# Norms, root and bias tables of the expert stage moved between the engines of one core

**Trace summary.** The page is one execution under the profiler, slowest core; times in us unless marked ns, Lnnn a source line. Parts: engine busy times, 40 slices in busy tenths (PEclk is TensorE's granted clock), DMA queues, the critical chain, the costliest instruction groups (busy, mean ns, idle before and its releaser), DMA issues. The chain is left out here.

```text
span 795.5 us, 17270 instructions
## 1 busy us (share of the span) xinstructions
PE 714.6 (90%) x5390; PEld 477.9 (60%) x5390; DVE 626.3 (79%) x1557; ACT 526.3 (66%) x952; POOL 504.0 (63%) x761
## 2 busy tenths in 40 slices
PE   5438699999999999999999999999998879699893
PEld 3226466666666666666666666666635657488672
DVE  4844688888888888898889987888895855777786
ACT  5521377777777777777776778767676546557662
POOL 8556656775677567766676787765062658446674
PEclk9859899999999999999999999999999979789997
DMA  6568788877877787778767888767604300033000
GB/s 188 129 199 262 230 243 247 244 225 225 258 225 221 222 261 228 219 225 258 218 201 215 230 248 228 220 197 229 177 1 139 136 1 0 5 107 103 14 14 27
DMA packets 172088, 139.67 MB, mean 176 GB/s; under 512 B 13360, under 2 KB 158448, under 8 KB 172000
## 3 DMA queue, kind: packets, MB, share of 16 engines
q1 hardware_dynamic: 170336, 135.61, 57.5%
q0 software_dynamic: 1088, 2.83, 1.3%
q10 hardware_dynamic: 576, 0.13, 0.1%
HBM read 97.38 MB, written 40.89 MB: 174 GB/s over the span
## 5 line engine op out<-in xcount | busy, mean ns | idle before, releaser
L996 ACT ACTIVATE probs<-tps 128x512 f32<-128x512 f32 x512 | 278.5, 597 | 117.9 <-PE tps L869 97.5
L1097 DVE TENSOR_REDUCE st<-nat 128x1 f32<-128x640 f32 (+1 forms) x256 | 218.3, 853 | 0.0
L1093 DVE CUSTOM_DVE_ANT_0 near<-nat,skew 128x384 f32<-128x384 f32 (+1 forms) x256 | 133.2, 520 | 79.9 <-PE nat L834 51.4
L786 POOL TENSOR_SCALAR fix<-cmask,raw 128x128 f32<-128x128 f32 x248 | 89.0, 380 | 153.3 <-ACT raw L1018 153.3
L821 PE MATMUL nat<-kst,qst 126*128 126x192 bf16 (+7 forms) x1056 | 155.4, 270 | 9.4 <-DMA pskew<-skew_ring 5.6
L790 POOL TENSOR_TENSOR raw<-raw,fix 128x1024 f32<-128x1024 f32 x62 | 146.9, 2370 | 5.2
L862 PE MATMUL tps<-qst,kst 128*128 128x512 bf16 (+3 forms) x512 | 141.8, 306 | 1.8 <-ACT probs L996 1.0
L906 PE MATMUL pv<-probs,vst 128*32 128x512 f32 x1024 | 136.4, 605 | 0.8 <-ACT probs L996 0.8
L1349 POOL TENSOR_TENSOR h_lo<-hf,h_hi 128x512 fp32r<-128x512 f32 x63 | 87.4, 1402 | 67.4 <-ACT hf L1543 67.4
L869 PE MATMUL tps<-ident,near 128*128 128x128 f32 x704 | 129.9, 274 | 0.0
L821 PEld LDWEIGHTS nat<-kst,qst 126*128 126x128 bf16 x1056 | 79.4, 97 | 60.7 <-DVE st L1093 29.6
(11 more groups left out here) (236 smaller groups left out, 1116.0 us busy)
## 6 DMA issues: line engine op xcount, KB each, us to landing
skew_ring<-raw SPq DMA_DIRECT2D x64, 512.0 KB, 4.0
skew<-skew_ring SPq DMA_DIRECT2D x32, 1024.0 KB, 6.1
pskew<-skew_ring SPq DMA_DIRECT2D x64, 512.0 KB, 6.0
probs<-gates_by_expert SPq DMA_DIRECT2D x4, 1536.0 KB, 9.1
kst<-kparts SPq DMA_DIRECT2D x32, 96.0 KB
skew_ring<-zeros SPq DMA_DIRECT2D x1, 2048.0 KB
kst<-kparts SPq DMA_DIRECT2D x32, 64.0 KB
raw<-in_L_ffn_W SPq DMA_DIRECT2D x2, 1024.0 KB, 10.8
```

The costliest lines, as they stand in the source:

```text
L786: last = nc.gpsimd.tensor_scalar(fix[:, t, :], mask[:], r[:, kind, t, col:col + 1], 0.0, ALU.mult, ALU.add)
L996: nc.scalar.activation(probs[:, n, :], tps[n % 2][:], ACT.Exp, scale=SCALE).then_inc(exp_done, 1)
L1093: nc.vector.tensor_tensor_reduce(out=near[u % 2][:, t, x0:x1], in0=nat[t % 2][:, 0:hi - lo], in1=skew[u % 2][:, t, x0:x1], scale=1.0, scal ...
L1097: nc.vector.reduce_max(st[:, t, 1:2], nat[t % 2][:, hi - lo:T], AX_X).then_inc(far_done, 1)
```

**Timings so far.**

| what | before |
|---|---|
| time, median of 3 runs (lowest, highest) | 798.12 us (795.61, 799.41) |
| profiled execution: time, span | 797.62 us, 795.5 us |
| busy, TensorE | 714.6 us, 90% |
| busy, VectorE | 626.3 us, 79% |
| busy, ScalarE | 526.3 us, 66% |
| busy, GpSimd | 504.0 us, 63% |
| mean granted clock of TensorE | 0.956 |

**Reference program.**

```python
x = L0_attn_x                                    # (2, 1024, 128)
x = layernorm(x + attn(x))                       # 16 heads of 8, relative positions, over 1024 keys
# experts, NE = 8, top 2 of 8, hidden 256
gating = softmax(x @ Wg + bg)
h = silu((x @ W1 + b1) * (x @ W3 + b3))
experts = h @ W2 + b2
mixed = sum(gating[top 2] * experts[top 2])
out = layernorm(x + mixed @ Wf + bf)             # layernorm over 128 features, eps 1e-5
```

**Modification.** The eight norms of batch 1's tokens go from GpSimd to ScalarE, with the square root by ScalarE and the reciprocal, and the product with the mean, by VectorE. The final norms of groups 0 to 2 and their roots are made only after the last unit: batch 0's eight tiles on ScalarE, group 2's four on GpSimd. bf is loaded in the prologue and added to batch 0's tokens by GpSimd in an attention slot; for batch 1 it is added tile by tile. b2's rows and Wf are loaded at the end of attention, and b2's table is built before the loop. Batch 1's gates begin four units earlier, with one operation to a unit.

```diff
...
             pool.dma_start(keep["bg"][:], a["L0_ffn_bg"].partition_broadcast(P)).then_inc(keep["w_gate"], 16)
+            pool.dma_start(keep["bf"][:], a["L0_ffn_bf"].partition_broadcast(P)).then_inc(keep["bf_in"], 16)
             head_mask(nc, pool, hmask, masks, 1)
...
     if part == 2:
-        nc.vector.tensor_tensor(t["beats"][:], other, mine, ALU.is_gt)
+        step(nc.vector.tensor_tensor(t["beats"][:], other, mine, ALU.is_gt))
+    if part == 3:
         step(nc.vector.tensor_tensor(t["ties"][:], other, mine, ALU.is_equal))
-    if part == 3:
+    if part == 4:
         lat = t["later"][:].rearrange("p e f -> p (e f)").unsqueeze(1).to_broadcast([P, NT, NE * NE])
         step(nc.vector.tensor_tensor(fl(t["ties"]), fl(t["ties"]), lat, ALU.mult))
+    if part == 5:
         step(nc.vector.tensor_tensor(fl(t["beats"]), fl(t["beats"]), fl(t["ties"]), ALU.add))
-    if part == 4:
+    if part == 6:
+        step(nc.vector.tensor_reduce(t["rank"][:], t["beats"][:], AX_X, ALU.add))
+    if part == 7:
         rank = t["rank"][:]
-        step(nc.vector.tensor_reduce(rank, t["beats"][:], AX_X, ALU.add))
         step(nc.vector.tensor_scalar(rank, rank, 1.5, None, ALU.is_lt))
...
         b0_step, later_set, g0_logit, g0_exp = (sem(n) for n in ("b0_step", "later_set", "g0_logit", "g0_exp"))
-        GATE_AT = {(H + 12, 6): 0, (H + 14, 4): 1, (UNITS, 4): 2, (UNITS, 5): 3, (UNITS, 7): 4}
-        GATE_EXP = (H + 13, 2)
+        GATE_AT = {(H + 12, 6): (0,), (H + 14, 4): (1,), (UNITS, 4): (2, 3), (UNITS, 5): (4, 5), (UNITS, 7): (6, 7)}
+        GATE_EXP, BIAS_AT = (H + 13, 2), H + 14
...
                 sp.dma_start(keep["b1"][:], a["L0_ffn_b1"].rearrange("e (c p) -> p e c", p=P)).then_inc(keep["b_up"], 16)
+            for e in range(NE):
+                sp.dma_start(keep["b2rep"][e * NT:(e + 1) * NT, :], a["L0_ffn_b2"][e].partition_broadcast(NT))\
+                    .then_inc(keep["b2_in"], 16)
+            sp.dma_start(keep["wf"][:], a["L0_ffn_Wf"]).then_inc(keep["wf_in"], 16)
...
                         .then_inc(keep["lo0_done"], 1)
+                if s == BIAS_AT:
+                    pool.wait_ge(p_done, len(PROJ_AT))
+                    pool.wait_ge(keep["bf_in"], 16)
+                    x = keep["xb"][:, 0:NT, :]
+                    nc.gpsimd.tensor_tensor(x, x, keep["bf"][:].unsqueeze(1).to_broadcast([P, NT, D]), ALU.add)\
+                        .then_inc(keep["x1_bf0"], 1)
                 if not unit(u):
...
         STATS_AT, MEANS_AT = {5: 2, 7: 3}, {6: 2, 8: 3}
-        ROOT_AT = 9
-        TOKENS_AT = {17: 2, 21: 3}
-        NORM_M, LOW_M, BIAS_M = 8, {14: 2, 18: 3}, {7: 0, 19: 1}
-        GATES_AT = 23
-        GATE_PARTS = {24: 0, 26: 1, 27: 2, 28: 3, 29: 4}
+        ROOT_AT, NORM_AT = 9, 11
+        TOKENS_AT = {14: 2, 17: 3}
+        LOW_M, BIAS_M = {11: 2, 14: 3}, 16
+        GATES_AT = 19
+        GATE_PARTS = {20: 0, 22: 1, 23: 2, 24: 3, 25: 4, 26: 5, 27: 6, 28: 7}
         FINAL_AT = {32: 0, 40: 1, 55: 2}
         OUT_AT, OUT_STATS_AT, OUT_MEANS_AT = ({n + i: g for n, g in FINAL_AT.items()} for i in (1, 2, 3))
-        ROOTS2_AT = {44: (0, 2), 59: (2, 3)}
-        OUT_M = 46
...
             weights(0)
-            sp.dma_start(wf[:], a["L0_ffn_Wf"]).then_inc(wf_in, 16)
-            sp.dma_start(bf[:], a["L0_ffn_bf"].partition_broadcast(P)).then_inc(wf_in, 16)
-            for e in range(NE):
-                sp.dma_start(b2rep[e * NT:(e + 1) * NT, :], a["L0_ffn_b2"][e].partition_broadcast(NT)).then_inc(b2_in, 16)
             weights(1)
...
             for g in range(GROUPS):
-                if g < GROUPS - 1:
-                    sp.wait_ge(od_first, 4 * g + 4)
+                if g < HALF_G:
+                    sp.wait_ge(od_act, 4 * g + 4)
+                elif g == HALF_G:
+                    sp.wait_ge(od_pool, 4)
                 else:
...
-            def add_bf(b):
-                x = x1[:, b * NT:(b + 1) * NT, :]
-                nc.gpsimd.tensor_tensor(x, x, bf[:].unsqueeze(1).to_broadcast([P, NT, D]), ALU.add).then_inc(x1_bf, 1)
-            def normalised(dst, src, i, done):
-                nc.gpsimd.tensor_scalar(dst, src, mv[:, i, 0:1], rstd[:, i:i + 1], ALU.subtract, ALU.mult).then_inc(done, 1)
-            for m in range(len(units)):
-                if m < LAST:
-                    low(m)
-                if m == 3:
-                    pool.wait_ge(b2_in, 16 * NE)
-                    pool.wait_ge(tm, 1)
-                if 3 <= m < 7:
-                    for i in (2 * m - 6, 2 * m - 5):
-                        nc.gpsimd.tensor_scalar(b2diag[:, i, :], b2rep[:], tile_mask[:, i:i + 1], 0.0, ALU.mult, ALU.add)\
-                            .then_inc(bd, 1)
-                if m in BIAS_M:
-                    pool.wait_ge(wf_in, 32)
-                    if BIAS_M[m] == 1:
-                        pool.wait_ge(x1T, GROUPS - HALF_G)
-                    add_bf(BIAS_M[m])
-                if m == NORM_M:
-                    pool.wait_ge(rr, 1)
-                if NORM_M <= m < NORM_M + NT:
-                    i = NT + m - NORM_M
-                    normalised(x1[:, i, :], y[:, i, :], i, x1_done)
+            pool.wait_ge(b2_in, 16 * NE)
+            pool.wait_ge(tm, 1)
+            for i in range(NT):
+                nc.gpsimd.tensor_scalar(b2diag[:, i, :], b2rep[:], tile_mask[:, i:i + 1], 0.0, ALU.mult, ALU.add)\
+                    .then_inc(bd, 1)
+            for m in range(LAST):
+                low(m)
...
                     nc.gpsimd.tensor_tensor(group(x_lo, g), xT[:, i:i + 4, :], group(x_hi, g), ALU.subtract).then_inc(x_lo_rest, 1)
-                if m == OUT_M:
-                    pool.wait_ge(rr2, 1)
-                if OUT_M <= m < OUT_M + NT:
-                    i = m - OUT_M
-                    normalised(y[:, i, :], y[:, i, :], i, od_first)
-            pool.wait_ge(rr2, 2)
+                if m == BIAS_M:
+                    pool.wait_ge(x1T, GROUPS - HALF_G)
+                if BIAS_M <= m < BIAS_M + NT:
+                    i = NT + m - BIAS_M
+                    nc.gpsimd.tensor_tensor(x1[:, i, :], x1[:, i, :], bf[:], ALU.add).then_inc(x1_bf, 1)
+            pool.wait_ge(rr2, 1)
             for i in range(NT, NT + 4):
-                normalised(y[:, i, :], y[:, i, :], i, od_first)
+                nc.gpsimd.tensor_scalar(y[:, i, :], y[:, i, :], mv[:, i, 0:1], rstd[:, i:i + 1],
+                                        ALU.subtract, ALU.mult).then_inc(od_pool, 1)
...
                     silu_full(n // 2 - 1)
+                if n == ROOT_AT:
+                    act.wait_ge(rs, 2)
+                    nc.scalar.activation(rstd[:, NT:NTOK], mv[:, NT:NTOK, 1], ACT.Sqrt, bias=epsc[:]).then_inc(rt, 1)
+                if n == NORM_AT:
+                    act.wait_ge(rr, 1)
+                if NORM_AT <= n < NORM_AT + 4:
+                    for i in range(NT + 2 * (n - NORM_AT), NT + 2 * (n - NORM_AT) + 2):
+                        nc.scalar.activation(x1[:, i, :], y[:, i, :], ACT.Identity, bias=nmr[:, i:i + 1],
+                                             scale=rstd[:, i:i + 1]).then_inc(x1_done, 1)
                 if n == GATES_AT + 2:
...
             nc.scalar.activation(warm[:], epsc[:], ACT.Sqrt)
+            act.wait_ge(rs2, GROUPS - 1)
+            i = NTOK - 4
+            nc.scalar.activation(rstd[:, 0:i], mv[:, 0:i, 1], ACT.Sqrt, bias=epsc[:]).then_inc(rt2, 1)
+            act.wait_ge(rr2, 1)
+            for j in range(NT):
+                nc.scalar.activation(y[:, j, :], y[:, j, :], ACT.Identity, bias=nmr[:, j:j + 1],
+                                     scale=rstd[:, j:j + 1]).then_inc(od_act, 1)
             act.wait_ge(rs2, GROUPS)
-            i = NTOK - 4
             nc.scalar.activation(rstd[:, i:NTOK], mv[:, i:NTOK, 1], ACT.Sqrt, bias=epsc[:]).then_inc(rt2, 1)
...
                 v.wait_ge(fin, g + 1)
-                if g % HALF_G == 0:
-                    v.wait_ge(x1_bf, g // HALF_G + 1)
+                if g == 0:
+                    v.wait_ge(keep["x1_bf0"], 1)
+                if g == HALF_G:
+                    v.wait_ge(x1_bf, NT)
                 nc.vector.tensor_tensor(y[:, 4 * g:4 * g + 4, :].rearrange("p t d -> p (t d)"), ps[bank][:],
...
+            def inverses(tiles, done):
+                step(nc.vector.reciprocal(rstd[:, tiles], rstd[:, tiles]))
+                nc.vector.scalar_tensor_tensor(out=nmr[:, tiles], in0=mv[:, tiles, 0], scalar=-1.0, in1=rstd[:, tiles],
+                                               op0=ALU.mult, op1=ALU.mult).then_inc(done, 1)
+            nc.vector.tensor_reduce(tile_mask[:], ident[0:NT * NE, 0:NT * NE].rearrange("p (e t) -> p t e", e=NE),
+                                    AX_X, ALU.add).then_inc(tm, 1)
             k = added_up = 0
...
                     means_of(MEANS_AT[n], 4 * (MEANS_AT[n] - HALF_G + 1), rs)
-                if ROOT_AT <= n < ROOT_AT + 4:
-                    v.wait_ge(rs, 2)
```

(37 more changed lines are left out.)

**Predicted.** The prediction took TensorE, whenever fed, as the limit of the expert stage, which loses waits and slow clocks behind them. It summed 23 us back and 5 given, 18 net, to 780 us, range 770 to 792.

**After the run.** The edit saved 2.9% of the run time.

The changed kernel took 774.7 us (median; 771.59 to 776.22), against 797.74 us for the kernel before on the same chip: ratio 0.9708, 95% interval 0.9669 to 0.9747, so 23 us or 2.9% less. The profiled execution took 774.06 us, its span is 772.3 us.

A forecast was written before the change was run, and what follows sets the result against it.

The forecast's parts named there:

- the three places: In the expert stage: GpSimd's wait for the root, 9 us; the second batch's gates, 9 us; VectorE's square roots, 5 us.
- First term: Before GpSimd's first norm: its 6.0 us root wait, TensorE's 6.4 us for h_lo and slow clock; 9 us back.
- Second term: Second batch's gates, used at unit 30: TensorE's 6.2 us wait and 3 to 4 us of slow clock; 9 us back.
- Third term: VectorE's square roots, two of three late, one in the closing stretch with VectorE in the chain; 5 us back.
- The deduction: ScalarE's root, table loads and norms, units 9 to 14: 3 to 4 us; crowded end 1 to 2; 5 given.
- The crowding at the end: Last 8 us: eight norms and three stores of 256 KB crowd together, costing 1 to 2 us.
- The rival of the prediction: Units 9 to 14: ScalarE's detour starves TensorE, clock falls, gates slip, stores lengthen the end; about 803 us; slower 0.04.

**Why the prediction was right, and where its terms were off.**

The prediction was 780 us, 770 to 792; the kernel took 774.7 us. The direction and the three places were right. Four parts of the change carry the gain of 2.9% (23 us): with the second batch's gates late again the kernel was 0.9% slower (7 us), with the tokens' norms and root put back as well 1.0% more (8 us), and that kernel was still 1.0% (8 us) faster than the one before. These three are steps of one way, so they must add up; the check is that the last 8 us are filled by two runs of their own, the final roots back between the units (0.7%, 5 us) and b2's table and bf moved alone in the kernel before (0.4%, 3 us). As differences of two ratios they are good to about 0.5% (4 us) to either side, the last one to 0.2%.

Times of stretches below lie between matmuls that TensorE makes once, at a fixed unit: its first projection of the second batch (unit 3), b2's products (units 14 and 30), the matmuls by Wf (units 32, 40, 55 and the end).

**The main cause.** TensorE, fed, makes a unit in about 2.1 us. It was held up by small work of other engines that was put in front of what it needed. The largest single piece is GpSimd's queue behind its ninth unit: it waited 6.0 us for an inverse root on VectorE with the subtractions (h_lo) behind it that TensorE needs. TensorE's longest wait for h_lo was 4.5 us; it was 3.9 us with b2's table and bf moved alone, and 1.4 us once the norms were out of that queue. That the queue was the cause, and not the engine that makes the root, is shown by a run with the root on VectorE and the norms on ScalarE: 774.94 us, no different from the changed kernel.

**First term: GpSimd's wait for the root, 9 us forecast, 11 measured** (8 us for the tokens' part, 10.5 by the stretches of the two profiles, and 3 for b2's table and bf). The mechanism was half of it. The prediction took the root's slowness as given; the trace shows why it was slow: an integer operation on eight columns lasted 5.53 us in place of 0.17, from GpSimd's start on b2's table to the end of an unbroken row of five of its operations. With b2's table and bf out of the way, and root, norms and queue as they were, that operation took 1.23 us and units 3 to 14 took 30.30 us in place of 34.05. The rest of the stretch came from the queue: with the norms on ScalarE it takes 26.77 us with the Newton root and 25.95 us with ScalarE's.

The Trainium skill states in SBUF — State Buffer, section Who interferes with whom, that GpSimd and certain VectorE operations (those with two inputs in SBUF among them) share one pair of ports, which the first to start holds for its whole instruction. The trace agrees as to the sort of operation: sums of two SBUF tiles took 977 ns on average, the same sums with one input in PSUM (the memory that TensorE writes) 684 ns. It does not agree as to the length in one case: the 5.53 us went through five instructions of GpSimd and not one.

**Second term: the gates, 9 us forecast, 7 measured.** With the gates alone late TensorE's wait of 6.2 us returned unchanged, but the granted clock fell less (0.83 over 20 us, 0.68 in the kernel before), so of the 3 to 4 us forecast for the slow clock about 1 us came back, what the 7 us leave beside the wait. The prediction named both the earlier start and the one operation a unit; only the start counted. Early but two to a unit, the kernel took 771.91 us.

**Third term: late square roots, 5 us forecast, 5 measured, in part by luck.** With them back the kernel took 778.79 us, 1.7 us more in units 40 to 55 and 2.9 us more from there to the last matmuls. But the prediction priced them by a mean of 2.3 us for the integer operation, and that mean comes mostly from the 5.53 us of the tokens' root: in the two late roots of the kernel before the same operation took 0.17 and 1.23 us. The late roots cost what they cost by many operations held for some 1.2 us each, five in the last root, and VectorE stood in the chain there.

**The deduction: 5 us forecast, about 1 seen. This is the step that failed in size.** The prediction charged 3 to 4 us for ScalarE's square root, table loads and norms in units 9 to 14, by its load alone. The run that took the root and the two loads off ScalarE, and gave the root to VectorE, was no faster, 774.94 us. And units 3 to 14 took 25.95 us with the detour: their 96 large matmuls at 0.233 us and the projections and transposes in between (0.89, 1.16 and 0.44 us) make 24.9 us, so all waits there together are about 1 us. ScalarE had room in its waits for TensorE (49.7 us over the stage before, 35.8 after). Nor was it over 80% loaded there in the kernel before: it was busy for 11.0 of the 20 us from 620 to 640 us; over 80% is what its operations would come to at TensorE's full pace (an estimate from their busy times, 1.74 us a unit against 2.1). In the changed kernel it was busy for 18.9 of those 20 us, and TensorE for 19.5. The crowding at the end, forecast at 1 to 2 us, is not resolved: from the last matmuls by Wf to the end it took 7.59 us before and 8.28 us after, but 8.58 us in the run with b2's table and bf moved alone, which has the old end.

The Trainium skill gives in ScalarE: Activation LUTs, section What ACT_TABLE_LOAD costs, 1283 ns for a load and some 1380 ns more for a drain. The trace has the 1283 ns; the square root began 0.01 us after the load and the load within 0.03 us of the operation before it, so no drain shows here.

**The rival of the prediction**, that ScalarE's detour would starve TensorE until its clock fell, did not happen: the granted clock was 1.00 in every 20 us from 620 to 760 us.

What stays open: with some 4 us to either side of each share their order among themselves, 8, 7 and 5 us, is not certain. The norms on ScalarE were not priced by themselves, and no run has the root made early with the norms left on GpSimd.

**What to carry to other kernels.**

Look in an in-order queue for a wait on something that is not ready, with work behind it that the limiting engine needs; moving the waiting work to another queue was worth more here than making it faster (the root ended 3.7 us earlier with b2's table and bf moved, and GpSimd still stood 4.3 us for it). A small operation that shows many times its usual duration in the trace may be held by another engine, as here: look at what ran until the moment it ended. When a change bundles several moves, undo each alone: here the earlier start of the gates paid and their spreading, which came with it, did not.

**What the hardware showed that was not expected.**

A small VectorE operation beside GpSimd usually ended with the GpSimd operation that ran when it began, also where GpSimd's next one followed without a gap. In the run with b2's table and bf moved alone one that began at 627.80 us ended at 629.10 us, and GpSimd's next had begun at 629.03 us:

```profile
629.03 1.31 POOL L1350 TENSOR_TENSOR h_lo<-hf,h_hi 128x512 fp32r<-128x512 f32 x1
```

The integer operation of the kernel before is the exception: one of 0.17 us when alone waited through five GpSimd operations for 5.53 us. What let it wait past the first stays open; the rule that a row of GpSimd operations shuts VectorE out does not follow from it. The products from PSUM beside it (gated, 681 ns on average in a stage with 63 operations of GpSimd of 1.4 us) were not lengthened.

TensorE's granted clock at the start of the expert stage differs from profile to profile: in three it stayed at 1.00 (2.4 GHz), in five it was 0.50 (1.2 GHz) for 3 to 4 us, from the first matmul on or from within 1 us of it. TensorE's work in the 4 us before was alike (1.86 and 1.81 us busy, 14 matmuls each, before and changed). From the first matmul of the stage to the first projection it took 6.73 us in the kernel before and 8.30 us in the changed one. The eight profiles have only values near these two: 6.7 us in three kernels, 8.2 to 8.3 us in five. So 1.6 us of the difference between two single profiles may be this and not the change; what decides it stays open. The start of the stage itself lay between 602.1 and 606.3 us in the eight. In the slow level a large matmul took 0.43 us in the chain, in the full one 0.23 to 0.24 us.
